# Latent attention: gate weights loaded early in pieces, the second half of the query path spread over head pairs 0 to 2, output products of pairs 0 to 3 put off

## The diff under test

The query weights of the second half get a home of their own, so that the gate weights (`fw[:, 0]`) can be loaded, in three pieces, once the first half's query product is done; up and down weights follow in three pieces each, further forward in the queue; the output weights, `aw` and the small tiles move too. The first of the 13 pieces is rounded behind pair 0's maximum. The second half's query product goes to bank 6, its turned queries, `q_big` 4 to 7 and `q_rank` 4 to 7 to bank 7, and `q_turn` 4 to 7 joins the rota of banks 4 and 5 that `turn_probs` uses. Their steps are spread over pairs 0 to 2, `turn_probs` of pair 0 stands in one piece before the scores of pair 2, and `project_out` of pairs 0 to 3 is issued in the turns of pairs 4 and 5, two in each, with four homes for `latT` in place of two. No computation is added or left out.

```diff
 
 
-    wq = at("wq", [P, 4, NC, 512], 28)
-    kcq = at("kcq", [P, 2, 4, 2, DCQ], 60)
-    wqr = at("wqr", [P, 2, 4, NQ, 2, R0], 84)
-    wkr = at("wkr", [P, 2, 4, DC], 96)
+    wq = (at("wq0", [P, 2, NC, 512], 28), at("wq1", [P, 2, NC, 512], 116))
+    kcq = (at("kcq0", [P, 4, 2, DCQ], 60), at("kcq1", [P, 4, 2, DCQ], 76))
+    wqr = at("wqr", [P, 2, 4, NQ, 2, R0], 88)
+    wkr = at("wkr", [P, 2, 4, DC], 19)
     wo = at("wo", [P, NP0, 2, D], 100)
 ...
-    latT = at("latT", [P, 2, 2, T], 16)
+    latT = at("latT", [P, 4, 2, T], 15)
 ...
-    qb_bank = lambda n: (2 if n < 4 else 4) + n % 2
-    qrT_bank = lambda n: 4 + n % 2 if n < 4 else 7
+    qb_bank = lambda n: 2 + n % 2 if n < 4 else 7
+
+    blocks_of = lambda g0, g1: [(g, k) for g in range(g0, g1) for k in range(4)]
+    turn_at = {item: n for n, item in enumerate(
+        blocks_of(0, 1) + [(1, 0), (1, 1), (1, 2), ("q", 4), (1, 3), ("q", 5), (2, 0), (2, 1), ("q", 6), (2, 2), ("q", 7), (2, 3)]
+        + blocks_of(3, NP0) + ["last"])}
+    turn_bank = lambda item: 4 + turn_at[item] % 2
+
+    def turn_free(pe, item):
+
+        if turn_at[item] >= 2:
+            pe.wait_ge(S["et_ready"], turn_at[item] - 1)
+
+    def turned(item):
+        return turn_at[item] + 1
 
 ...
-        for hf in range(2):
+        def query_weights(hf):
             for i in range(2):
-                sp.dma_start(wq[:, 2 * hf:2 * hf + 2, 2 * i:2 * i + 2], a["wq"][hf, i]).then_inc(wq_loaded[2 * hf + i], 16)
-            sp.dma_start(kcq[:, hf], a["kcq"][hf]).then_inc(kcq_loaded[hf], 16)
-            if hf == 0:
-                sp.dma_start(cosq, a["cosq"]).then_inc(S["tabq_loaded"], 16)
-                sp.dma_start(sinq, a["sinq"]).then_inc(S["tabq_loaded"], 16)
-                sp.dma_start(kv, a["ctx"]).then_inc(S["kv_loaded"], 16)
-                sp.dma_start(sink, a["sink"]).then_inc(S["tabk_loaded"], 16)
-                sp.dma_start(cosk, a["cosk"]).then_inc(S["tabk_loaded"], 16)
+                sp.dma_start(wq[hf][:, :, 2 * i:2 * i + 2], a["wq"][hf, i]).then_inc(wq_loaded[2 * hf + i], 16)
+
+        def rank_weights(hf):
             sp.dma_start(wqr[:, hf], a["wqr"][hf]).then_inc(qw_loaded[hf], 16)
             sp.dma_start(wkr[:, hf], a["wkr"][hf]).then_inc(qw_loaded[hf], 16)
 
+        def network(m, k):
+            for i in range(3):
+                sp.dma_start(fw[:, m, 4 * i:4 * i + 4], a[k][:, 4 * i:4 * i + 4]).then_inc(fw_loaded[3 * m + i], 16)
+
+        query_weights(0)
+        sp.dma_start(kcq[0], a["kcq"][0]).then_inc(kcq_loaded[0], 16)
+        sp.dma_start(cosq, a["cosq"]).then_inc(S["tabq_loaded"], 16)
+        sp.dma_start(sinq, a["sinq"]).then_inc(S["tabq_loaded"], 16)
+        sp.dma_start(kv, a["ctx"]).then_inc(S["kv_loaded"], 16)
+        sp.dma_start(sink, a["sink"]).then_inc(S["tabk_loaded"], 16)
+        sp.dma_start(cosk, a["cosk"]).then_inc(S["tabk_loaded"], 16)
+        rank_weights(0)
+        query_weights(1)
+        sp.wait_ge(S["q_full"], 1)
+        network(0, "fgate")
+        sp.dma_start(kcq[1], a["kcq"][1]).then_inc(kcq_loaded[1], 16)
         sp.dma_start(kckv, a["kckv"]).then_inc(S["kckv_loaded"], 16)
+        rank_weights(1)
+        sp.wait_ge(S["qb_full"], 4)
+        network(1, "fup")
+        sp.dma_start(wo[:, 0:4], a["wo"][:, 0:4]).then_inc(wo_loaded[0], 16)
         sp.wait_ge(S["q_full"], 2)
-        sp.dma_start(fw[:, 0], a["fgate"]).then_inc(fw_loaded[0], 16)
-        sp.dma_start(wo[:, 0:4], a["wo"][:, 0:4]).then_inc(wo_loaded[0], 16)
+        sp.dma_start(wo[:, 4:8], a["wo"][:, 4:8]).then_inc(wo_loaded[1], 16)
+        sp.wait_ge(S["qrd_full"], 2)
+        network(2, "fdown")
+        sp.wait_ge(S["qabs_ready"], 2)
+        sp.dma_start(aw, a["aw"]).then_inc(S["aw_loaded"], 16)
         sp.dma_start(seen, a["seen"]).then_inc(S["small_loaded"], 16)
         sp.dma_start(a_bias, a["a_bias"].unsqueeze(0).to_broadcast([T, 2, D])).then_inc(S["small_loaded"], 16)
         sp.dma_start(a_bv, a["a_bv"]).then_inc(S["small_loaded"], 16)
@@ -590,12 +615,6 @@
         with nc.allow_non_contiguous_dma(reason="eight numbers to each token"):
             sp.dma_start(r_eb, a["r_eb"].unsqueeze(0).to_broadcast([T, E1])).then_inc(S["small_loaded"], 16)
             sp.dma_start(r_io, a["iota"].unsqueeze(0).to_broadcast([T, E1])).then_inc(S["small_loaded"], 16)
-        sp.wait_ge(S["qb_full"], NP0)
-        sp.dma_start(fw[:, 1], a["fup"]).then_inc(fw_loaded[1], 16)
-        sp.dma_start(wo[:, 4:8], a["wo"][:, 4:8]).then_inc(wo_loaded[1], 16)
-        sp.wait_ge(S["qabs_ready"], 2)
-        sp.dma_start(aw, a["aw"]).then_inc(S["aw_loaded"], 16)
-        sp.dma_start(fw[:, 2], a["fdown"]).then_inc(fw_loaded[2], 16)
 ...
-                    ins = mm(pe, ps[side[gg], (1, 4)[hf], :], xc(c), wq[:, 2 * hf + gg, c, :], c == 0, c == NC - 1)
+                    ins = mm(pe, ps[side[gg], (1, 6)[hf], :], xc(c), wq[hf][:, gg, c, :], c == 0, c == NC - 1)
 ...
-            if j >= 2:
-                if hf:
-
-                    pe.wait_ge(S["et_ready"], j - 1)
-                else:
-                    pe.wait_ge(S["qb_used"], n - 1)
+            if n > 4:
+                pe.wait_ge(S["qb_used"], n)
+            elif j >= 2:
+                pe.wait_ge(S["qb_used"], n - 1)
             for gg in range(2):
-                ins = mm(pe, ps[side[gg], qb_bank(n), 0:DCQ], qT[:, j, gg * T:(gg + 1) * T], kcq[:, hf, j, gg, :], True, True)
+                ins = mm(pe, ps[side[gg], qb_bank(n), 0:DCQ], qT[:, j, gg * T:(gg + 1) * T], kcq[hf][:, j, gg, :], True, True)
             ins.then_inc(S["qb_full"], 1)
 
         def q_turn(n):
-            if n < 4:
-                pe.wait_ge(S["qb_used"], n + 1)
-                if n >= 2:
-                    pe.wait_ge(S["qrT_ready"], n - 1)
-            else:
-                pe.wait_ge(S["qr_added"], n - 3)
-                pe.wait_ge(S["qrT_ready"], n)
-                if n == 4:
-                    pe.wait_ge(S["qabs_ready"], 1)
+            pe.wait_ge(S["qb_used"], n + 1)
+            if n >= 2:
+                pe.wait_ge(S["qrT_ready"], n - 1)
             for c in range(NQ):
                 cols = slice(c * P, (c + 1) * P)
-                ins = pe.transpose(ps[:, qrT_bank(n), cols], qa[:, n % 2, cols], ident)
-                if n < 4:
-                    ins = mm(pe, ps[:, qrT_bank(n), cols], qb[:, n % 2, cols], ident, False, True)
+                pe.transpose(ps[:, 4 + n % 2, cols], qa[:, n % 2, cols], ident)
+                ins = mm(pe, ps[:, 4 + n % 2, cols], qb[:, n % 2, cols], ident, False, True)
             ins.then_inc(S["qrT_full"], 1)
 
+        def q_turn_late(n):
+            pe.wait_ge(S["qr_added"], n - 3)
+            turn_free(pe, ("q", n))
+            for c in range(NQ):
+                cols = slice(c * P, (c + 1) * P)
+                ins = pe.transpose(ps[:, turn_bank(("q", n)), cols], qa[:, n % 2, cols], ident)
+            ins.then_inc(S["et_full"], 1)
 ...
-        queries(1, range(NC // 2))
+        queries(1, (0,))
         half_scores(pe, 0, 0)
         half_scores(pe, 0, 1)
-        queries(1, range(NC // 2, NC))
+        queries(1, (1, 2, 3))
         half_scores(pe, 1, 0)
         queries_turn(1)
         half_scores(pe, 1, 1)
+        for k in range(4):
+            turn_probs(pe, 0, k)
+
+        half_scores(pe, 2, 0)
+        half_scores(pe, 2, 1)
+        mix(pe, 0, 0)
+        turn_probs(pe, 1, 0)
         q_big(4)
+        mix(pe, 0, 1)
+        turn_probs(pe, 1, 1)
+        mix(pe, 0, 2)
+        mix(pe, 0, 3)
         q_big(5)
-        turn_probs(pe, 0, 0)
+        turn_probs(pe, 1, 2)
+        q_turn_late(4)
+        turn_probs(pe, 1, 3)
+
+        half_scores(pe, 3, 0)
+        project(pe, 0)
+        half_scores(pe, 3, 1)
+        q_turn_late(5)
         q_big(6)
-        q_turn(4)
+        mix(pe, 1, 0)
+        turn_probs(pe, 2, 0)
+        mix(pe, 1, 1)
+        q_big(7)
+        turn_probs(pe, 2, 1)
+        q_turn_late(6)
+        mix(pe, 1, 2)
+        mix(pe, 1, 3)
+        turn_probs(pe, 2, 2)
+        q_turn_late(7)
         q_rank(4)
-        turn_probs(pe, 0, 1)
-        q_turn(5)
-        half_scores(pe, 2, 0)
-        q_big(7)
         q_rank(5)
-        q_turn(6)
-        turn_probs(pe, 0, 2)
-        turn_probs(pe, 0, 3)
+        turn_probs(pe, 2, 3)
         q_rank(6)
-        q_turn(7)
-        half_scores(pe, 2, 1)
+        project(pe, 1)
         q_rank(7)
+
+        mix(pe, 2, 0)
+        turn_probs(pe, 3, 0)
+        mix(pe, 2, 1)
         q_abs(1)
-        for g in range(1, NP0 - 1):
-            if g >= 2:
-                half_scores(pe, g + 1, 0)
-                project(pe, g - 2)
-                half_scores(pe, g + 1, 1)
-            for k in range(3):
-                mix(pe, g - 1, k)
-                if k == 2:
-                    mix(pe, g - 1, 3)
-                turn_probs(pe, g, k)
-            if g >= 2:
-                project_out(pe, g - 2)
+        turn_probs(pe, 3, 1)
+        mix(pe, 2, 2)
+        half_scores(pe, 4, 0)
```

(174 more changed lines are left out.)

3 lines of the change are left out of this document (removed).

## What the kernel has to compute

```python
def _L0_xattn_ref(hidden_q, kv_c, Wq, w_kc_q, w_kc_kv, W_qr, W_kr, Wo):
    # 16 heads, 128 wide; q_big is 384 wide, rank 64
    q_hk = (hidden_q @ Wq.T).reshape(Bv, Sv, H, K)
    q_big = jnp.einsum('bshk,hkq->bshq', q_hk, w_kc_q)
    q_big = _apply_rope(q_big, sin_q[None, :, None, :], cos_q[None, :, None, :])
    kv_r = _apply_rope(kv_c, sin_k[None], cos_k[None])
    q_r = jnp.einsum('bshq,hqr->bhsr', q_big, W_qr)
    k_r = jnp.einsum('bld,hdr->bhlr', kv_r, W_kr)
    scores = jnp.einsum('bhsr,bhlr->bhsl', q_r, k_r)
    attn = jax.nn.softmax(scores, axis=-1)
    ctx_c = jnp.einsum('bhsl,bld->bhsd', attn, kv_r)
    ctx_lat = jnp.einsum('bhsd,hkd->bhsk', ctx_c, w_kc_kv)
    ctx = ctx_lat.transpose(0, 2, 1, 3).reshape(Bv, Sv, H * K)
    return ctx @ Wo.T

def _L0_ffn_ref(x, gate_w, up_w, down_w, gate_scale, up_scale, down_scale):
    # each weight is rounded to float8_e4m3 before its product
    gate = jax.nn.silu(_quantized_matmul(x, gate_w, gate_scale))
    up = _quantized_matmul(x, up_w, up_scale)
    return _quantized_matmul(gate * up, down_w, down_scale)

x = x + _L0_xattn_ref(_layernorm(x), ctx_512, ...)
x = x + _L0_attn_ref(_layernorm(x), ...)
x = x + _L0_ffn_ref(_layernorm(x), ...)
# then the same three kinds of block once more (layer 1)
```

## Baseline

| | |
|---|---|
| median of 2 runs | 243.23 us (242.15 to 244.32) |
| the profiled execution's own time | 243.21 us |
| its span on the slowest core | 241.2 us |
| TensorE matmul busy | 217.4 us, 90% |
| VectorE busy | 144.0 us, 60% |
| ScalarE busy | 93.2 us, 39% |
| matmul's share of the chain that ended last | 73% |
| load of `kcq`, share of that chain as the page has it | 6% |
| main DMA queue | 60.64 MB, 78.4% of 16 engines' time |

### One profiled run, no edit

How to read it: one execution, slowest core, us unless ns; L and a number is a source line. 1 busy time by engine, 2 the same in 40 slices (tenths; PEclk the granted TensorE clock), 3 DMA queues, 4 the chain that set the end, 5 groups by cost and what they waited for, 6 DMA issues and landing times.

```text
span 241.2 us, 4046 instructions; the slowest of 8 cores (239.1 to 241.2 us)
## 1 busy us (share of the span) xinstructions
PE 217.4 (90%) x1648; PEld 156.8 (65%) x1648; DVE 144.0 (60%) x322; ACT 93.2 (39%) x203; POOL 7.1 (3%) x14
## 2 busy tenths in 40 slices
PE   8649989798897999999989899888999989999994
PEld 7315875567895898898845575667843344877462
DVE  1314875656599999999967977764151135237300
ACT  2010252258848777875631643204112113012320
POOL 1000000131000000000000000000000010000000
PEclk9997999999999999999999999997999999999999
DMA  4999999999999999191438999999999999820000
GB/s 96 272 302 338 332 354 330 340 304 304 300 316 348 344 337 322 43 277 73 164 94 217 303 304 302 349 326 345 326 344 287 354 330 300 314 90 0 0 3 22
DMA packets 8750, 60.96 MB, mean 253 GB/s; under 512 B 1924, under 2 KB 2820, under 8 KB 5788
## 3 DMA queue, kind: packets, MB, share of 16 engines
q1 hardware_dynamic: 8652, 60.64, 78.4%
q10 hardware_dynamic: 80, 0.07, 0.1%
HBM read 60.57 MB, written 0.13 MB: 252 GB/s over the span
## 4 chain that ended last, share of the span: by engine, by line
PE 73%; DVE 12%; DMA 6%; ACT 4%; issue 2%; SPq 1%; DVEq 0%; ACTq 0%
PE ps L252 63%; DMA kcq<-in_kcq 6%; PE ps L371 4%; DVE s_st L1297 1%; PE ps L727 1%; DVE fw L472 1%; DVE fw_q L473 1%; ACT Ex L1123 1%; PE ps L984 1%; DVE aE L1395 1%; DVE a_st L1390 1%; PE ps L301 1%; PE ps L764 1%; ACT ET L436 1%; SPq L569 1%
## 5 line engine op out<-in xcount | busy, mean ns | idle before, releaser
L252 PE MATMUL ps<-kv,ET 128*128 128x128 f32 x208 | 26.9, 275 | 0.0
L252 PEld LDWEIGHTS ps<-kv,ET 128*128 128x128 f32 x208 | 25.3, 192 | 0.0
L436 ACT COPY ET<-ps 128x512 f32<-128x512 f32 (+2 forms) x32 | 16.8, 536 | 13.9 <-PE ps L371 12.0
L472 DVE TENSOR_TENSOR fw<-fw,fr_m 128x1024 f32<-128x1024 f32 x17 | 20.8, 1225 | 0.6
L473 DVE TENSOR_TENSOR fw_q<-fw,fr_m 128x1024 bf16<-128x1024 f32 x17 | 20.8, 1225 | 0.6
L1123 ACT ACTIVATE Ex<-ps,s_st 128x804 f32<-128x804 f32 (+2 forms) x24 | 16.7, 708 | 7.6 <-DVE s_st L1300 7.4
L462 ACT ACTIVATE fr_m<-fw 128x1024 bf16<-128x1024 f32 x18 | 19.2, 1064 | 0.0
L371 PE MATMUL ps<-ident,Ex 128*128 128x128 f32 x104 | 16.5, 276 | 2.2 <-ACT ET L436 1.6
L1297 DVE TENSOR_REDUCE s_st<-ps 128x1 f32<-128x804 f32 (+2 forms) x24 | 15.7, 703 | 3.8 <-PE ps L252 3.7
L252 PE MATMUL ps<-ident 128*128 128x128 f32 x114 | 17.0, 301 | 0.0
L252 PEld LDWEIGHTS ps<-ident 128*128 128x128 f32 x114 | 15.4, 211 | 1.9 <-issue 1.7
(11 more groups left out here) (235 smaller groups left out, 391.4 us busy)
## 6 DMA issues: line engine op xcount, KB each, us to landing
wq<-in_wq SPq DMA_DIRECT2D x4, 1024.0 KB, 16.5
wo<-in_wo SPq DMA_DIRECT2D x2, 2048.0 KB, 23.8
gwv<-in_gwv SPq DMA_DIRECT2D x2, 2048.0 KB, 19.8
gwk<-in_gwk SPq DMA_DIRECT2D x2, 2048.0 KB, 15.3
gwo<-in_gwo SPq DMA_DIRECT2D x2, 2048.0 KB, 24.8
kcq<-in_kcq SPq DMA_DIRECT2D x2, 1536.0 KB, 19.6
fw<-in_fgate SPq DMA_DIRECT2D x1, 3072.0 KB, 14.3
fw<-in_fup SPq DMA_DIRECT2D x1, 3072.0 KB, 21.0
```

Of the source, the lines that this page charges most:

```text
L252: return pe.matmul(o, lhsT, rhs, start=first, stop=last, skip_group_check=True)
L436: act.copy(ET[:, 4 * k:4 * k + w, :].rearrange("p j r -> p (j r)"), ps[:, 4 + n % 2, 0:w * P]).then_inc(S["et_ready"], 1)
L472: link(dve.tensor_tensor(pair_of(fw, d), pair_of(fw, d), mark, ALU.add))
```

## Measured

Run time went up by 2.8%.

The changed kernel is slower. Its median is 250.23 us against 244.23 us for the kernel before, timed beside it; the ratio of the two is 1.0275 (95% interval 1.0232 to 1.0318). The range forecast was 238.0 to 243.0 us.

A forecast was written before the change was run, and what follows sets the result against it. TensorE was taken to bound the latent attention; 1.6 and 0.8 us of waits plus about 0.8 us other idle time, 3.2 us won, less 0.4 us for VectorE, gave 243.2 - 2.8 = 240.4 us, range 238.0 to 243.0.

The forecast's parts named there:

- TensorE bounds the attention: Latent attention: TensorE sets the end, busy for all of 10.00 us from 80 to 90 us.
- its idle time is all that can be won: Latent attention, 40 to 80 us: TensorE idles 5.56 us; only that can be won, nothing behind 80 us.
- two named waits: TensorE in the attention: 1.6 us for a probability copy and 0.8 us for the copied ranks, both taken as gone.
- the charge of 0.4 us for VectorE: Latent attention: a maximum standing behind a rounding piece on VectorE can hold TensorE; 0.4 us charged against the gain.
- the added work: VectorE before 80 us: some two more rounding pieces, about 5.6 us, on top of 29.2 of 40 us busy.
- The strongest way to the other side: VectorE's rounding pieces delay maxima of pairs 1 to 3 and rotations, 2.8 us twice: 245.6 us; slower by over 2% 0.04.
- the loads would do no harm: Moved weight loads: same bytes, each early enough at the rates above 300 GB/s; no cost charged.

## Review

### Why the prediction was wrong

The forecast was 240.4 us, within 238.0 to 243.0; measured were 250.2 us, 2.75% above the kernel before.

**That TensorE bounds the attention, and that its idle time is all that can be won, held.** The loss came as idle time and slow time of TensorE inside the attention: the next block starts at 129.35 us in place of 123.55 (medians of the cores), and from there to the end it takes 116.9 us, 117.1 us before.

**That two named waits would go, held.** The waits of 1.6 us for a probability copy and of 0.8 us for the copied ranks are not in the changed trace, and by 60 us TensorE had done 2.08 us more work. The change gave there what it could give, and lost more behind it.

**The step that failed is the charge of 0.4 us for VectorE.** The prediction added up VectorE's work over 40 us (29.2 us, and about 5.6 us more), found that it fits, and took delays of the maxima as small. But the sum of a stretch doesn't say what an instruction stands behind. The changed order put one rounding piece, 2.9 us, before pair 3's second maximum and the rotation of query 6, and one before the rotation of query 7, and TensorE's next instructions needed just these: it waited 1.0 us for the first and 2.6 us for the second. With those pieces behind the rotations, and nothing else altered, both waits vanished and the attention ended 3.2 us earlier, at 126.15 us; counted on each core from its first scores on, it got shorter by 3.6 to 4.9 us. That is the main cause. The kernel before had this kind of wait already, and the prediction had read it so: its 1.6 us were spent on a probability copy that ran at 74.96 us, behind an exponential that began at 72.90, behind a maximum that VectorE began only at 70.73 us, after a rounding piece. Further waits of the kind in the new order were priced at 0.4 us in all. Nor was the added work itself right: from 35 to 80 us VectorE starts five rounding pieces before the change and five after it, and from 40 to 80 us it is busy for 29.2 us before and 28.4 us after. The pieces did not become more; they came to stand in worse places. The Trainium skill, in "PSUM — Partial Sum Buffer", section "Engine vs sequencer instructions", calls the queues of ScalarE, VectorE and GpSimd strict FIFO (what is issued first runs first). The trace agrees: the rotation of query 7 starts at 67.42 us, when the piece ahead of it ends, while its input, computed by 64.5 us, lay ready.

**A second wait was not seen at all.** The new order of TensorE puts the scores of pair 4 behind three of the four context products of pair 2. Between them and the scores of pair 5 only the fourth and two turns of probabilities are left; in the kernel before all four, the turns and an output product lay there. That doesn't cover the maximum and the exponential, and TensorE waited 2.5 us at 86.4 us. The late query path isn't what makes this wait: with the rotations first it stayed at 2.5 us. With two output products put there, this wait was filled and the attention ended 1.3 us earlier (2.5 us earlier, counted on each core from its first scores on, among cores with as many falls of the clock); a new wait of 1.4 us took back part.

**The price of a wait was taken as the wait alone.** Behind the 2.5 us wait the granted clock fell on all eight cores, to 0.66 over 85 to 90 us on the slowest. Behind the 2.6 us wait it fell on four of the eight, on the slowest from 1.00 to 0.74 over 70 to 75 us. TensorE was at the lower of its two levels, 1.2 in place of 2.4 GHz, for part of each. On the slowest core the attention behind 35 us holds 2.5 us more idle time than before the change (9.2 against 6.7) and 4.0 us more busy time for the same products (86.8 against 82.8). What the clock itself costs is less than these 4.0 us. The four cores with both falls took 1.3 us longer from their first scores to the end of the attention than the four with the second alone (94.4 to 94.7 us against 93.1 to 93.2). With the two waits filled by products that nothing reads, the waits as long as before, the clock stayed at 1.00 and all eight cores took 91.6 to 91.8 us: 2.9 us less where there had been two falls, 1.55 us less where there had been one. So on the slowest core the clock cost 2.9 us. The Trainium skill, in "TensorE: Matmul & The Clock Gate", section "What's actually happening", says that "the default state is throttled, and activity releases the throttle". The trace agrees in that from 35 to 130 us the clock fell only at or right behind one of the two waits, and not at all with the waits filled; but the first wait was followed by a fall on four cores only.

**The strongest way to the other side was the right story, and too small.** It had VectorE's pieces delay maxima and rotations, for 245.6 us and a chance of 4%. It lacked the clock and the wait of pair 4, and ended 4.6 us below the measured time.

**That the loads would do no harm, held.** A kernel that keeps the new homes, the early loads in pieces and TensorE's spread of the query path, but with the rotations first, two output products forward, ScalarE's part of the rounding behind the copies that TensorE needs, and three in place of two pieces before the rest of the absorbed queries, took 0.9939 of the kernel before (0.9900 to 0.9979), and its attention ended at 123.4 us, 123.55 before. So those parts don't cost the 5.8 us. What each of them gives or costs by itself wasn't tried.

### What to carry to other kernels

When a change moves filler work on an engine that isn't the bottleneck, don't ask whether it fits into the stretch: go through that engine's new order and ask of each instruction that the bottleneck waits for which piece now stands ahead of it. Moving a piece away from one such instruction is only a gain if it doesn't come to stand before the next: with three of the pieces between the maxima of pairs 4 and 5 TensorE waited 4.5 us one pair later, and at most 1.7 us once one of them had gone into a gap of 2.1 us. And a wait of TensorE is to be priced with the slower clock that can follow it; here that was 1.3 to 1.55 us for each fall. Work that can be put off is best kept for just such a wait.

### What had not been expected of the hardware

The clock's fall was not alike on all cores. In one execution of the changed kernel the wait of 2.6 us was the same on all eight to 0.01 us, and four cores fell to the lower level behind it while four did not; with only the two output products moved, five did. What decides it isn't shown.

The attention's end spread over 3.1 us on the eight cores (127.5 to 130.6), where it had spread over 1.0 us before the change, but that isn't a cost of the clock alone. The cores already began their first scores 1.9 us apart, and in the kernel that was no slower than the one before, with the clock at 1.00 throughout, the end spread over 3.3 us. The 1.0 us is from a single execution, in which the spans of the cores lay 2.1 us apart; in most later ones of that same kernel it was 2.0 to 4.5 us.
